# A Mamba block and a mixture of experts: copies, softplus and first down products put elsewhere, fewer products of zeros

### Which function is being tuned?

```python
# x (4,256,256), ctx_1024 (4,256,128); two gains g_xattn, g_ffn; 16 states, 2 x 128 channels, 8 experts, top 2
def _ssm_forward(hidden_states, z, in_proj_w, conv_w, conv_b, x_proj_w, dt_proj_w, dt_proj_b, A_log, D):
    x = jnp.einsum('ed,bld->bel', in_proj_w, hidden_states)
    xp = jnp.pad(x, ((0, 0), (0, 0), (DC - 1, 0)))
    xc = jax.lax.conv_general_dilated(xp, conv_w[:, None, :], window_strides=(1,), padding='VALID', dimension_numbers=('NCH', 'OIH', 'NCH'), feature_group_count=DI)
    u = jax.nn.silu(xc + conv_b[None, :, None])
    x_dbl = jnp.einsum('ke,bel->bkl', x_proj_w, u)
    dt_lo = x_dbl[:, :DR]
    Bm = x_dbl[:, DR:DR + DS]
    Cm = x_dbl[:, DR + DS:]
    delta = jax.nn.softplus(jnp.einsum('er,brl->bel', dt_proj_w, dt_lo) + dt_proj_b[None, :, None])
    A = -jnp.exp(A_log)

    def step(state, xs):
        d_t, B_t, C_t, u_t = xs
        dA = jnp.exp(d_t[..., None] * A)
        state = state * dA + (d_t * u_t)[..., None] * B_t[:, None, :]
        y_t = jnp.einsum('ben,bn->be', state, C_t)
        return (state, y_t)
    ...
    y = y + D[None, :, None] * u
    y = y * jax.nn.silu(z)
    return jnp.swapaxes(y, 1, 2)

def _L0_ffn_ref(x, router_w, gate_proj, up_proj, down_proj):
    scores = jnp.einsum('btd,de->bte', x, router_w).astype(jnp.float32)
    routing_weights, routing_idx = jax.lax.top_k(jax.nn.softmax(scores, axis=-1), K)
    routing_weights = (routing_weights / jnp.sum(routing_weights, axis=-1, keepdims=True)).astype(x.dtype)
    ...
    gate = jnp.einsum('bted,edf->btef', dispatched, gate_proj)
    up = jnp.einsum('bted,edf->btef', dispatched, up_proj)
    act = jax.nn.silu(gate) * up
    expert_out = jnp.einsum('btef,efd->bted', act, down_proj)
    return jnp.einsum('bted,bte->btd', expert_out, combine_weights)

x = x + jnp.tanh(g_xattn[0]) * _L0_xattn_ref(ctx_1024, _layernorm(x, axis=-1), ...)
x = x + jnp.tanh(g_ffn[0]) * _L0_ffn_ref(_layernorm(x, axis=-1), ...)
```

### Which lines change?

- The rows of x_proj (B, C and the dt part; 40x256) are copied out of PSUM by VectorE, no longer by ScalarE: those of sequence 0 in the middle of the statistics of x (after 4 of 8 `bn_stats`), the others after step 8 of body 0 (before: ScalarE, step 4).
- dt_proj moves from step 4 to step 8, the softplus block from step 7 to step 8 of ScalarE's body 0.
- ScalarE copies the high parts of the gate weights at steps 6 and 7 (before 5 and 6), those of the up weights at steps 0 and 1 of body 1 (before steps 9 and 11 of body 0). GpSimd takes four low parts in body 0 and four in body 1 (before six and two).
- The products of zeros ahead of the turn of xn in body 1 are 3, not 12.
- The turn of the third quarter and the downs of the first one come at step 15 of the same body; those of the next quarters come a step or so earlier in the next one.

```diff
--- before.py
+++ after.py
@@ -53,11 +53,11 @@
     ]
 
 
-    HIGH_AT = {5: (0,), 6: (1,), 9: (2,), 11: (3,)}
-
-
-    LOW_AT = [9, 10, 11, 12, 13, 14]
-    LOW_THEN = [3, 4]
+    HIGH_AT = {6: (0,), 7: (1,)}
+
+
+    LOW_AT = [8, 9, 10, 11]
+    LOW_THEN = [3, 4, 5, 6]
 
     def on_dve(b, n):
         return n in ON_DVE[b]
@@ -404,7 +404,7 @@
                         inv_std(b - 1)
                     if not on_dve(b, n):
                         c_times_h(b, n)
-                    if not ffn and n == 8:
+                    if not ffn and n == 7:
                         low_router()
                     if not ffn and n in LOW_AT:
                         low_weights(LOW_AT.index(n))
@@ -448,11 +448,6 @@
                     last = act.activation(u[:, b, c, :], wb[k][:, c * L:(c + 1) * L], ACT.Silu, bias=convb[:, c:c + 1])
                 last.then_inc(w_read[k], 1)
 
-            def x_proj_out(b):
-                k = bank_of("xp", b)
-                act.wait_ge(w_full[k], nth("xp", b) + 1)
-                act.activation(xs[:, b, :], wb[k][0:XW, 0:L], ACT.Copy).then_inc(w_read[k], 1)
-
             def softplus(b):
                 k = bank_of("dt", b)
                 act.wait_ge(w_full[k], nth("dt", b) + 1)
@@ -557,10 +552,7 @@
                             conv_silu(k)
                         z_silu(0)
                         act.preload_act_table_set(EXP_SET)
-                    if not ffn and n == 4:
-                        for k in range(1, B):
-                            x_proj_out(k)
-                    if not ffn and n == 7:
+                    if not ffn and n == 8:
                         act.preload_act_table_set(SOFTPLUS_SET)
                         for k in range(1, B):
                             softplus(k)
@@ -572,6 +564,8 @@
                         z_turned(0)
                     if ffn and n == 0:
                         skip_product(b)
+                    if b == 1 and n < EC:
+                        high_weights(EC + n)
                     if b >= 2 and n == 0:
                         hidden_out(b - 2, 2)
                     if b >= 2 and n == 1:
@@ -608,7 +602,6 @@
             for c in range(EC):
                 act.wait_ge(w_full[c], 1)
                 act.activation(u[:, 0, c, :], wb[c][:, 0:L], ACT.Silu, bias=convb[:, c:c + 1]).then_inc(w_read[c], 1)
-            x_proj_out(0)
             act.preload_act_table_set(SOFTPLUS_SET)
             for c in range(EC):
                 act.wait_ge(w_full[c], 2)
@@ -642,10 +635,12 @@
 
         @block.vector
         def _(dve):
-            def z_stats():
+            def z_rows(first, last):
                 dve.wait_ge(ld_x, 16)
-                for k in range(B * TC):
+                for k in range(first, last):
                     dve.bn_stats(zst[:, k, :], x_sb[:, k // TC, k % TC, :]).then_inc(zchain, 1)
+
+            def z_sums():
                 for k in range(B * TC):
                     dve.wait_ge(zchain, B * TC)
                     dve.bn_aggr(zmv[:, k, :], zst[:, k, :]).then_inc(zchain, 1)
@@ -721,6 +716,11 @@
                 dve.wait_ge(dbu_ready, FIRST)
                 dve.sem_inc(w_read[k], 1)
 
+            def x_proj_out(b):
+                k = bank_of("xp", b)
+                dve.wait_ge(w_full[k], nth("xp", b) + 1)
+                dve.tensor_copy(xs[:, b, :], wb[k][0:XW, 0:L]).then_inc(w_read[k], 1)
+
             def gate_y(b):
 
                 dve.wait_ge(turned, NS * (b + 1))
@@ -836,6 +836,9 @@
                             c_times_h(0, n)
                         if n == 1:
                             z_shift()
+                        if n == 8:
+                            for k in range(1, B):
+                                x_proj_out(k)
                         continue
                     scan(b, n)
                     if n > 0 and on_dve(b, n - 1) and not on_dve(b, n):
@@ -873,7 +876,10 @@
             dve.wait_ge(aexp_ready, 1)
             dve.tensor_scalar(a_neg[:, :, :].rearrange("p c n -> p (c n)"), a_exp[:, :], -1.0, None, ALU.mult)\
                .then_inc(a_ready, 1)
-            z_stats()
+            z_rows(0, B)
+            x_proj_out(0)
+            z_rows(B, B * TC)
+            z_sums()
             dve.wait_ge(w_read[0], 2)
             dve.wait_ge(w_read[1], 2)
             dve.tensor_tensor(flat(du[:, 0, :, :]), flat(delta[:, 0, :, :]), flat(u[:, 0, :, :]), ALU.mult).then_inc(du_ready, 1)
@@ -1100,32 +1106,28 @@
                 ffn = b > 0
                 for n in range(NS):
                     if n >= TLAG:
-                        if n == TLAG and b >= 2:
-                            downs_of(b - 2, 1)
                         if n == TLAG and b > 0:
                             skip_term(b)
                         turn_state(b, n - TLAG)
                     elif b > 0:
                         turn_state(b - 1, n - TLAG + NS)
-                    if b >= 2 and n == 0:
-                        turn_hidden(b - 2, 2)
                     if b >= 2 and n == 1:
                         turn_hidden(b - 2, 3)
-                        downs_of(b - 2, 0)
-                    if b >= 2 and n == 3:
+                        downs_of(b - 2, 1)
+                    if b >= 2 and n == 2:
                         downs_of(b - 2, 2)
                     if not ffn and n == 2:
                         in_proj_of(3)
                         for k in range(1, B):
                             x_proj(k)
-                    if not ffn and n == 4:
+                    if not ffn and n == 8:
                         for k in range(1, B):
                             dt_proj(k)
                     if not ffn and n == 14:
                         turn_z(0)
                     if b == 1 and n == 4:
                         pe.wait_ge(w_read[2], nth("sc", 0))
-                        keep_warm(wb[2], 12)
+                        keep_warm(wb[2], 3)
                     if ffn and n == 4:
                         turn_xn(b - 1)
                     if b == 1 and n == 4:
@@ -1153,7 +1155,7 @@
                     if ffn and n == 14:
                         turn_hidden(b - 1, 1)
                         turn_z(b)
-                    if b == B - 1 and n == 15:
+                    if ffn and n == 15:
                         turn_hidden(b - 1, 2)
                         downs_of(b - 1, 0)
```

### What does the profiler show before the change?

How to read it: one execution, slowest core, us unless ns; L and a number is a source line. 1 busy time by engine, 2 the same in 40 slices (tenths; PEclk the granted TensorE clock), 3 DMA queues, 4 the chain that set the end, 5 groups by cost and what they waited for, 6 DMA issues and landing times.

```text
span 194.4 us, 2815 instructions
## 1 busy us (share of the span) xinstructions
PE 161.6 (83%) x922; PEld 136.3 (70%) x922; DVE 150.8 (78%) x296; ACT 119.6 (62%) x245; POOL 133.3 (69%) x127
## 2 busy tenths in 40 slices
PE   7779986962809995996979979978896999989994
PEld 7648973851609974884768758767775888878883
DVE  0788995958999498899997898999699897364410
ACT  3359389999764346965947398585648942262320
POOL 1165897799997959686899999999999740200000
PEclk9996999788555899999999999999999999999999
DMA  5904999499445005600500850000010000010001
GB/s 153 326 28 164 381 428 406 130 422 425 182 192 217 0 0 216 217 3 0 216 3 5 264 216 0 2 3 2 0 54 3 0 0 0 0 57 0 0 19 35
DMA packets 6797, 23.18 MB, mean 119 GB/s; under 512 B 1144, under 2 KB 4096, under 8 KB 4736
## 3 DMA queue, kind: packets, MB, share of 16 engines
q1 hardware_dynamic: 5168, 21.69, 29.7%
q10 hardware_dynamic: 1616, 1.33, 2.2%
HBM read 21.84 MB, written 1.18 MB: 118 GB/s over the span
## 4 chain that ended last, share of the span: by engine, by line
PE 28%; DVE 20%; POOL 19%; ACT 17%; issue 10%; DMA 3%; DVEq 0%; SPq 0%; POOLq 0%
POOL dbu L356 12%; PE wb L1068 5%; POOL ch L366 5%; PE yb L952 3%; DVE conv_h L675 3%; DVE hps L675 3%; PE wb L1007 3%; ACT dab L486 3%; DMA conv_h<-in_conv_w_t 3%; PE wb L1097 3%; PE wb L1009 2%; PE wb L1008 2%; DVE raw_gs L807 2%; ACT dab L469 2%; DVE dab L685 2%
## 5 line engine op out<-in xcount | busy, mean ns | idle before, releaser
L356 POOL TENSOR_TENSOR dbu<-du,b_rows 128x512 f32<-128x512 f32 x62 | 78.0, 1279 | 2.7 <-DMA b_rows<-bc_hbm 2.5
L486 ACT ACTIVATE dab<-delta,a_neg 128x255 f32<-128x255 f32 x96 | 41.0, 464 | 29.6 <-DVE conv_h L675 15.8
L952 PE MATMUL yb<-consts_sb,ch 128*128 128x128 f32 x256 | 41.4, 300 | 10.3 <-DVE ch L707 8.9
L952 PEld LDWEIGHTS yb<-consts_sb,ch 128*128 128x128 f32 x256 | 33.9, 155 | 17.1 <-DVE ch L707 11.4
L366 POOL TENSOR_TENSOR ch<-conv_h,c_rows 128x512 f32<-128x512 f32 x25 | 32.0, 1280 | 9.5 <-DVE conv_h L675 9.5
L675 DVE TENSOR_TENSOR_SCAN conv_h<-dab,dbu 128x512 f32<-128x512 f32 x25 | 29.8, 1206 | 0.0
L675 DVE TENSOR_TENSOR_SCAN hps<-dab,dbu 128x512 f32<-128x512 f32 x23 | 28.1, 1224 | 1.8 <-ACT dab L486 0.5
L1007 PE MATMUL wb<-whi,ctx_hi 128*128 128x512 f32 x56 | 24.1, 430 | 4.3 <-ACT raw_gs L539 3.6
L1068 PE MATMUL wb<-down_sb,raw_gs 128*128 128x256 f32 x112 | 25.9, 380 | 0.3 <-DVE raw_gs L807 0.3
L1068 PEld LDWEIGHTS wb<-down_sb,raw_gs 128*128 128x128 f32 x112 | 20.5, 190 | 2.9 <-DVE raw_gs L807 0.5
L1009 PE MATMUL wb<-whi,ctx_lo 128*128 128x512 f32 x56 | 22.0, 393 | 0.0
(11 more groups left out here) (150 smaller groups left out, 261.4 us busy)
## 6 DMA issues: line engine op xcount, KB each, us to landing
b_rows<-bc_hbm SPq DMA_DIRECT2D x7, 1024.0 KB, 5.2
c_rows<-bc_hbm SPq DMA_DIRECT2D x7, 1024.0 KB, 4.6
raw_gs<-in_w_gate_up SPq DMA_DIRECT2D x1, 2048.0 KB, 12.8
x_sb<-in_x ACTq DMA_DIRECT2D x1, 1024.0 KB, 8.2
down_sb<-in_w_down SPq DMA_DIRECT2D x1, 1024.0 KB, 16.6
out<-x_sb SPq DMA_DIRECT2D x3, 256.0 KB, 2.2
conv_h<-in_conv_w_t SPq DMA_DIRECT2D x1, 512.0 KB, 4.9
b_rows<-bc_hbm SPq DMA_DIRECT2D x1, 512.0 KB, 6.3
```

The lines of the kernel that those rows point to most:

```text
L356: gp.tensor_tensor(halves(dbu[:, g % RING, :]), du[:, b % 2, :, :], row_of(b_rows, b, n), ALU.mult)\
L486: last = act.activation(dst[:, c, 1:L], delta[:, b, c, 1:L], ACT.Exp, scale=a_neg[:, c, n:n + 1])
L952: return pe.matmul(yb[:, o:o + P], src[:, c, t * P:(t + 1) * P], ident, start=start, stop=stop, is_transpose=True)
```

### How long did it take before?

| what | value |
|---|---|
| time, median of 3 runs | 195.65 us (195.59 to 196.48) |
| the profiled execution: time / span | 196.15 us / 194.4 us |
| busy, share of the span | TensorE 83%, VectorE 78%, GpSimd 69%, ScalarE 62% |
| chain that ended last, by engine | TensorE 28%, VectorE 20%, GpSimd 19%, ScalarE 17%, issue 10%, DMA 3% |
| granted TensorE clock 50.0 to 54.0, 54.0 to 58.8, 58.8 to 62.4 us | 0.50, 0.50, 0.50 |
| granted TensorE clock 62.4 to 66.0, from 66.0 us on | 0.76, 1.00 (0.99 at the very end) |

### What did the forecast say?

It took VectorE and ScalarE to pace each other in sequence 0's scan loop, and GpSimd the later bodies. Terms -1.0 + 0.3 - 2.2 + 0.3 = -2.6 us, less 0.3 swallowed later, gave 193.3 us, range 192.1 to 195.0.

### Faster or slower?

The kernel now needs 0.76% less time.

| | before | changed |
|---|---|---|
| time, median | 195.84 us (195.59 to 196.48, 4 runs) | 194.42 us (194.22 to 194.77, 4 runs) |
| ratio | | 0.9924, 95% interval 0.9895 to 0.9953 |
| profiled execution: time / span | 196.15 / 194.4 us | 194.77 / 192.6 us |

The change makes the kernel 1.4 us faster. Every ratio and its interval is taken over fast executions alone, which leaves out one of 195.75 us in the third experiment, and is not the quotient of the two medians.

A forecast was written before the change was run, and what follows sets the result against it.

The forecast's parts named there:

- TensorE's queue of 12 zeros: Body 1, ahead of the turn of xn: with 3 products left, about 2.2 us of VectorE's 2.49 us idle come back.
- Body 0: Sequence 0's scan loop: softplus stall shrinks to about 1.2 us, VectorE's copies cost about 0.75 us; roughly 1.0 us gained.
- The prologue: First x_proj copy amid VectorE's statistics makes them end about 0.3 us after du could start; cost 0.3 us.
- GpSimd's two more subtractions: Body 1: two more low-part subtractions, 2.5 us, mostly hidden in GpSimd's idle time, such as 2.01 us; charged 0.3 us.
- the downs are even: Reordered downs: they come out even, as TensorE has room there; no time charged.
- Nothing swallowed later: Later, GpSimd-paced bodies: they were to swallow part of the gain; 0.3 us taken off.
- The strongest other way: Body 1: with nine fewer zeros the clock recovers late, gate products run at half speed; near 197.0 us; slower 0.07.

The follow-up runs named there:

- the third experiment: The changed kernel with the x_proj rows of sequences 1 to 3 copied by ScalarE at step 4 again, softplus kept at step 8; 193.12 us, ratio 0.9879.

### Why was the prediction right in direction and 1.1 us too low?

**The main cause: nine products of zeros on the end path.** The forecast said that TensorE's queue of 12 zeros made VectorE wait 2.49 us for the high part of xn, and that about 2.2 us would come back. That is the cause of the measured gain. With 12 zeros put back into the changed kernel the time was 195.85 us (ratio to before 0.9997, 0.9962 to 1.0033); with 3 zeros as the only edit of the kernel before it was 193.56 us (0.9918, 0.9883 to 0.9953). The change as a whole took 194.42 us (0.9924). The size of the term was 1.86 us in the profiled executions (9.93 to 8.07 us between the gating of y and the low part of xn), a little under the forecast, because the turn of xn itself ran at half clock and took 0.85 us against 0.44 us and VectorE still stalled 0.63 us. Where the clock comes back early, 12 zeros cost less: 8.91 us in that stretch, against 7.36 us with 3 zeros and the copies of sequences 1 to 3 on ScalarE, so 1.55 us.

**Body 0: the step that was wrong.** The forecast gave it -1.0 us, from taking the x_proj copies off ScalarE and from one more decay ahead of the softplus block. The stall fell from 2.88 to 1.44 us and not to 1.2, and the three copies held VectorE for 0.99 us (the next scan started at 37.72 us, the copies at 36.73) and not 0.75; together -0.45 us, as the stretch from the first dbu product to the gating of y shows (40.53 to 40.08 us, less the small product znm). The reason given was half wrong. With the three copies put back on ScalarE, and softplus kept at its later step, the same stretch was another 0.55 us shorter, although the stall was 1.91 us. So the later softplus, with the dt_proj products that moved with it, gives 1.0 us (40.53 to 39.53 us), and moving the copies takes 0.55 us of it back. What the forecast did not see is a wait that runs from VectorE to ScalarE: the last decay ahead of the block goes into the bank of VectorE's product of state 8. Work put ahead of that product on VectorE delays the block on ScalarE (0.81 us of wait there), and then VectorE stalls on the block.

**The prologue: the size came out, in part by luck.** The forecast was +0.3 us, since the first copy and its wait break VectorE's statistics, which had only 0.23 us to spare before du; they would end about 0.3 us after du could start. From the landing of the convolution weights to the first dbu product the changed kernel needed 0.33 us more, and with every x_proj copy back on ScalarE du started 0.2 to 0.3 us earlier. But the statistics ended 0.82 us after du's input delta was ready, not 0.3, and delta itself was ready 0.37 us earlier, since ScalarE's table load no longer stood behind the copy. The forecast had neither, and they nearly cancel. Single executions differ by as much as the term: this stretch took 9.76, 10.05 and 9.90 us in the three kernels with the first copy on ScalarE, 10.09 to 10.32 us in four of those with it on VectorE, and 11.26 us in a fifth, whose TensorE was granted 0.50 in the projections ahead of the product that the copy waits for.

**GpSimd's two more subtractions: right that they hide, charged too much.** The forecast charged 0.3 us. The pause of 2.01 us that it counted on was not there to be used: it went with VectorE's stall, also where 3 zeros were the only edit. The later pauses (1.18 us and 0.50 us with the weights and the downs back at their old places) took the subtractions in. With only the weights and the downs back at their old places the time was 193.84 us (0.9914, 0.9877 to 0.9950). From the low part of xn to the next gating of y that kernel took 28.66 us and the changed one 28.85 us; the new places with the copies of sequences 1 to 3 on ScalarE took 28.65 us. From that gating to the last VectorE instruction it was 95.86 us with the old places and 95.85 us in the changed kernel, so the downs are even, as forecast.

**Nothing swallowed later.** The forecast took off 0.3 us for the later bodies, which GpSimd paces. From the gating of y of sequence 1 to the last VectorE instruction it was 95.90 us before and 95.85 us after. The gain of body 1 arrived whole at the end.

**The sum.** The terms as the traces have them are -0.45 + 0.33 - 1.86 + 0.09 - 0.05 = -1.9 us, where the forecast had -2.3. The medians moved by 1.4 us, and the interval of the ratio (0.9895 to 0.9953) reaches from 0.9 to 2.1 us. A term of +0.33 us lies outside the span of the profile, and the forecast had none such: the time is 1.80 us longer than the span before the change and 2.13 us after it, and 1.80 us again with the copies of sequences 1 to 3 back on ScalarE. What it is no trace shows. With it the sum is -1.6 us. The 0.2 us that are left are less than executions of one and the same kernel differ by (the kernel before took 194.59 to 197.39 us in 21 executions on one chip).

**The strongest other way did not happen, but its mechanism was there.** It said that with nine fewer zeros the clock returns late and the gate products run at half speed. In the profiled execution of the changed kernel the clock was 0.64 on average from 64 to 65 us and 1.00 behind, just in time: the gate products behind it ran at full clock. Only the three zeros and the turn of xn paid the half clock. With no zeros at all ahead of the turn the kernel took 193.81 us (0.9899, 0.9860 to 0.9937), and in its profiled execution the clock was back before the turn, so the zeros were not needed for the clock there.

### What carries over to other kernels?

- Products of zeros that keep TensorE's clock up stand in a queue: count them as a cost for whoever waits for the next real product. Here nine of them were nearly the whole gain, and in four of the eight profiled executions the clock was back under the work ahead of the turn of xn, before a zero was issued.
- Before moving a copy from one engine to another in a two-engine ring, follow both directions. A copy that is small on either side is dear on the engine whose next result gates the other engine's long block. Here 0.84 us on ScalarE was cheaper than 0.99 us on VectorE: body 0 was 0.55 us longer with the copies on VectorE, and the time outside the span 0.33 us.
- One wait can be shortened by parts that cancel: a later softplus was worth 1.0 us, and the copies moved with it took back 0.55 us. Test such parts one by one.

### What did the runs show of the hardware?

The moment at which TensorE's clock comes back is not the kernel's alone. In every profiled execution TensorE stood at 0.50 while it waited for the gating of y, and took up work with the same 16 turns. In the changed kernel it took up work at 58.89 us and was granted 0.50 to 64 us, 0.64 to 65 us and 1.00 from there; in the one with weights and downs back it took up work at 59.70 us, and these windows show the clock back already:

```profile
61.00:62.00 1.00, 1.00 (x6) 1.00 (x6) 1.00 (x2) 0.23 (x1) 0.88 (x2) 0.50 0.65 131
62.00:63.00 1.00, 1.00 (x9) 1.00 (x8) 1.00 (x2) 1.00 (x3) 0.97 (x2) 0.71 0.78 328
63.00:64.00 1.00, 0.99 (x10) 0.80 (x9) 0.87 (x2) 1.00 (x4) 1.00 (x2) 1.00 1.03 410
```

In that stretch this moved the low part of xn by 0.71 us (8.07 and 7.35 us) between kernels whose TensorE has the same work there; it was 7.36 us with the copies of sequences 1 to 3 on ScalarE, an edit of body 0 alone. The two levels are 1.2 and 2.4 GHz. The Trainium skill, in "TensorE: Matmul & The Clock Gate", Part 1, says that the gate's watching is free-running, and that one kernel therefore shows different numbers of slow products from run to run; these traces agree, with 12 zeros in 3.77 us in the kernel before and in 2.84 us in the changed kernel with 12 zeros. Of ten executions of the latter, three took 194.66 to 194.81 us at a mean granted clock of 0.947 and seven 195.75 to 196.65 us at 0.921 to 0.938.

A change of ScalarE's table cost 1.28 us and nothing beside it. In the changed kernel's rows the last decay starts at 39.60 us and takes 0.88, the load starts at 40.49 and softplus at 41.78 us. The Trainium skill, in "ScalarE: Activation LUTs", What ACT_TABLE_LOAD costs, has 1283 ns for the load, which agrees, and about 1380 ns more for a drain with every switch; here the measurement decides, as 0.01 us lay on either side of the load.

A copy of 40x256 out of PSUM was cheaper on ScalarE: three took 0.89 us there and 1.06 us on VectorE. I had expected 0.75 us on VectorE. The Trainium skill, in "Perfetto Trace Analysis", Optimizing Scalar/DVE Operations, gives about 51 ns of access overhead for ScalarE and about 125 ns for VectorE on PSUM; the traces agree in sign, with (1.06 - 0.89) / 3 = 0.06 us for each copy.
